# Causal attention in pairs of units, with the mask added on TensorE

### What is the reference?

```python
def attn(X):                       # X is the layer-normed x
    q, k, v = (split_heads(X @ W + b) for W, b in ((Wq, bq), (Wk, bk), (Wv, bv)))
    scores = jnp.einsum('bhqd,bhkd->bhqk', q, k) / jnp.sqrt(64.)
    scores = jnp.where(tril(ones(S, S)), scores, -jnp.inf)
    out = jnp.einsum('bhqk,bhkd->bhqd', jax.nn.softmax(scores, axis=-1), v)
    return merge_heads(out) @ Wo + bo

def ffn(x):                        # int32 weights, times 1/127
    return (silu(x @ wg.T) * (x @ wu.T)) @ wd.T

x = x + layernorm(attn(layernorm(x)))
x = x + layernorm(ffn(layernorm(x)))
```

### What was edited?

The walk takes two units at a time: both scores, then the masks of both if they are diagonal, then P times V of the two units four behind. P has six buffers, two of them in the place of xn. On a diagonal unit TensorE adds a constant 128x128 triangle of -1e30 to the scores in PSUM, one matmul of 128 columns for each head with the identity as weights, and the exp is released after that. DVE no longer multiplies a mask. At a group's end DVE copies bank 4 and ACT copies bank 5, each with a semaphore of its own. The reciprocal and the scaling of a group come 1 and 3 units later in the walk.

```diff
-        for i in range(PER_PAIR):
+        for i in range(0, PER_PAIR, 2):
             u = lo + i
-            done += cost[i]
+            done += cost[i] + cost[i + 1]
             yield ("score", u)
-            if u >= 1 and is_diag(u - 1):
-                yield ("mask", u - 1)
-            if u >= 3:
+            yield ("score", u + 1)
+            if is_diag(u):
+                yield ("mask", u)
+                yield ("mask", u + 1)
+            if u >= 4:
+                yield ("av", u - 4)
                 yield ("av", u - 3)
                 if u - 3 in GROUP_END:
                     g = GROUP_END[u - 3]
                     yield ("fin", g)
-                    due.setdefault(u + 5, []).append(("recip", g))
-                    due.setdefault(u + 11, []).append(("scale", g))
+                    due.setdefault(u + 6, []).append(("recip", g))
+                    due.setdefault(u + 14, []).append(("scale", g))
...
-        return s_p[:, 1024 * (u % 4):1024 * (u % 4 + 1)]
+        return s_p[:, 1024 * (u % 6):1024 * (u % 6 + 1)]
...
@@ TensorE
-                                  start=True, stop=True, skip_group_check=True)
+                                  start=True, stop=not is_diag(u), skip_group_check=True)
+                if not is_diag(u):
+                    m.then_inc(m_sc, 1)
+            elif ev[0] == "mask":
+                u = ev[1]
+                for i in range(2):
+                    m = pe.matmul(bank(2 * (u % 2) + i)[:, 0:128], IDT, NEVER, start=False, stop=True,
+                                  skip_group_check=True)
                 m.then_inc(m_sc, 1)
             elif ev[0] == "av":
...
-                if is_diag(u):
-                    pe.wait_ge(m_mk, DIAG_NO[u])
...
-                        pe.wait_ge(m_oc, 2 * g - 1 + i)
+                        pe.wait_ge((m_oa, m_ob)[i], g)
...
@@ ScalarE
-                if u >= 4:
-                    act.wait_ge(m_av, u - 3)
+                if u >= 6:
+                    act.wait_ge(m_av, u - 5)
...
+            elif ev[0] == "fin":
+                g = ev[1]
+                act.wait_ge(m_av, G_LAST[g] + 1)
+                if g >= 3:
+                    act.wait_ge(m_den[g % 3], 32 * (g // 3))
+                    act.wait_ge(m_on, 2 * (g - 2))
+                act.copy(oab(g, 1), bank(5)).then_inc(m_ob, 1)
...
@@ VectorE
-            if ev[0] == "mask":
-                u = ev[1]
-                v.wait_ge(m_ex, u + 1)
-                blk = p_at(u).rearrange("p (i n) -> p i n", i=2)[:, :, 0:128]
-                v.tensor_tensor(blk, blk, MASK2.rearrange("p (i n) -> p i n", i=2),
-                                ALU.mult).then_inc(m_mk, 1)
-            elif ev[0] == "qk":
+            if ev[0] == "qk":
...
-                for i in range(2):
-                    v.tensor_copy(oab(g, i), bank(4 + i)).then_inc(m_oc, 1)
+                v.tensor_copy(oab(g, 0), bank(4)).then_inc(m_oa, 1)
```

More of the change, by code:

```diff
@@ L117, in attention_walk @@
                 yield todo.pop(0)[1]
-    yield ("mask", NU - 1) if is_diag(NU - 1) else ("none",)
-    for u in range(NU - 3, NU):
+    for u in range(NU - 4, NU):
         yield ("av", u)
@@ L206, in build_program @@
     dWd = nc.dram_tensor("wd", [NHC, 128, 1024], I32, kind="ExternalInput").ap()
-    dCst = nc.dram_tensor("consts", [128, 640], BF16, kind="ExternalInput").ap()
+    dCst = nc.dram_tensor("consts", [128, 512], BF16, kind="ExternalInput").ap()
     dY = nc.dram_tensor("y", [S, D], F32, kind="ExternalOutput").ap()
@@ L218, in build_program @@
     for name, size in (("v", 49152), ("q", 32768), ("k", 8192), ("wqk", 12288), ("xt", 32768),
-                       ("wv", 8192), ("p", 8192), ("oab", 12288), ("r", 4096), ("q2", 8192),
-                       ("xs", 16384), ("xn", 4096), ("bv", 4096), ("bo", 4096), ("cst", 1280),
+                       ("wv", 8192), ("xn", 4096), ("p", 8192), ("oab", 12288), ("r", 4096), ("q2", 8192),
+                       ("xs", 16384), ("bv", 4096), ("bo", 4096), ("cst", 1024),
                        ("stg", 2048), ("junk", 2048), ("small", 2496)):
@@ L234, in build_program @@
     s_wv = sbuf("s_wv", 4096, BF16, "wv")
-    s_p = sbuf("s_p", 4096, BF16, "p")
+    s_p = sbuf("s_p", 6144, BF16, "xn")
     s_oab = sbuf("s_oab", 3072, F32, "oab")
@@ L242, in build_program @@
     s_bo = sbuf("s_bo", 1024, F32, "bo")
-    s_cst = sbuf("s_cst", 640, BF16, "cst")
+    s_cst = sbuf("s_cst", 512, BF16, "cst")
     s_stg = sbuf("s_stg", 1024, BF16, "stg")
@@ L261, in build_program @@
     IDT = s_cst[:, 0:128]
-    MASK2 = s_cst[:, 128:384]
-    ONES = s_cst[:, 384:512]
-    NEG8 = s_cst[:, 512:640]
+    NEVER = s_cst[:, 128:256]
+    ONES = s_cst[:, 256:384]
+    NEG8 = s_cst[:, 384:512]
     bq = s_small[:, 0:8]
@@ L339, in build_program @@
     m_ex = sem("exp_out")
-    m_mk = sem("mask_out")
     m_av = sem("av_pe")
-    m_oc = sem("o_copied")
+    m_oa = sem("o_a_copied")
+    m_ob = sem("o_b_copied")
     m_rc = sem("den_inv")
@@ L614, in pe_prog @@
                         bank_free[b] = (m_ex, NU)
-                    bank_free[4] = (m_oc, 2 * 32 - 1)
-                    bank_free[5] = (m_oc, 2 * 32)
+                    bank_free[4] = (m_oa, 32)
+                    bank_free[5] = (m_ob, 32)
                 b = (6 if j < 4 else 2 * (j % 2)) + h
@@ L723, in act_prog @@
                 act.wait_ge(m_sc, u + 1)
-                if u >= 4:
-                    act.wait_ge(m_av, u - 3)
+                if u >= 6:
+                    act.wait_ge(m_av, u - 5)
                 if u == 0:
-                    act.wait_ge(m_xn, NJ)
+                    act.wait_ge(m_xt, NJ)
                 if u % PER_PAIR == 0:
@@ L745, in act_prog @@
                 j = ev[1]
+                if j == 0:
+                    act.wait_ge(m_av, NU)
                 act.wait_ge(m_rb, j + 1)
@@ L897, in dve_prog @@
                 v.wait_ge(m_ib[g % 2], 32 * (g // 2 + 1))
+                v.wait_ge(m_ob, g + 1)
                 for i in range(2):
@@ L1103, in spread @@
         def spread(g):
-            sp.wait_ge(m_oc, 2 * g + 2)
+            sp.wait_ge(m_oa, g + 1)
             sp.dma_start(dDen[g, 0:1, :], oab(g, 0)[64:65, :]).then_inc(m_den[g % 3], 16)
+            sp.wait_ge(m_ob, g + 1)
             sp.dma_start(dDen[g, 1:2, :], oab(g, 1)[0:1, :]).then_inc(m_den[g % 3], 16)
@@ L1145, in sp_prog @@
             sp.wait_ge(m_yo[i], 64)
[L1148 to L1151, removed]
     G_LAST = {g: u for u, g in GROUP_END.items()}
@@ L1185 @@
     wd = np.ascontiguousarray(np.asarray(L0_ffn_w_down, np.int32).T.reshape(NHC, 128, D))
-    consts = np.zeros((128, 640), dtype=ml_dtypes.bfloat16)
+    consts = np.zeros((128, 512), dtype=ml_dtypes.bfloat16)
     consts[:, 0:128] = np.eye(128, dtype=f32)
-    keep = np.triu(np.ones((128, 128), f32))
-    consts[:, 128:256] = keep
-    consts[:, 256:384] = keep
-    consts[:, 384:512] = 1.0
-    consts[:, 512:640] = -0.125
+    consts[:, 128:256] = np.tril(np.full((128, 128), -1e30, f32), -1)
+    consts[:, 256:384] = 1.0
+    consts[:, 384:512] = -0.125
     nc = build_program()
```

### Where does the old version spend its time?

How to read it: one execution, slowest core, us unless ns; L and a number is a source line. 1 busy time by engine, 2 the same in 40 slices (tenths; PEclk the granted TensorE clock), 3 DMA queues, 4 the chain that set the end, 5 groups by cost and what they waited for, 6 DMA issues and landing times.

```text
span 1117.4 us, 15991 instructions; the slowest of 8 cores (1112.9 to 1117.4 us)
## 1 busy us (share of the span) xinstructions
PE 1011.8 (91%) x4855; PEld 413.5 (37%) x4952; DVE 410.6 (37%) x745; ACT 480.7 (43%) x554; POOL 210.8 (19%) x401
## 2 busy tenths in 40 slices
PE   3989889888988888877989999999999999999996
PEld 1433222322222222222344444444444444444442
DVE  3534354454434444443766512111111221222222
ACT  2747566656666767676665531111111111101101
POOL 3552111120202121220464410000000010101111
PEclk9899999999999999998999999999999999999999
DMA  9524101010130101141084245333333230132231
GB/s 232 170 40 69 36 21 39 11 39 11 30 68 25 36 30 30 31 159 32 11 208 161 83 82 92 60 59 59 59 57 57 39 57 1 57 113 101 89 113 57
DMA packets 35057, 76.06 MB, mean 68 GB/s; under 512 B 12768, under 2 KB 12896, under 8 KB 34720
## 3 DMA queue, kind: packets, MB, share of 16 engines
q0 software_dynamic: 11728, 35.66, 16.9%
q1 hardware_dynamic: 22816, 39.20, 10.7%
q10 hardware_dynamic: 432, 0.17, 0.1%
HBM read 87.33 MB, written 14.94 MB: 92 GB/s over the span
## 4 chain that ended last, share of the span: by engine, by line
PE 76%; DVE 7%; issue 5%; ACT 5%; DMA 4%; POOL 2%; SPq 0%; DVEq 0%; ACTq 0%; POOLq 0%
PE ps L672 15%; PE ps L648 14%; PE ps L655 14%; PE ps L589 9%; PE ps L470 8%; PE ps L569 6%; PE ps L626 4%; PE ps L458 4%; ACT s_p L732 4%; DVE s_oab L886 3%; DVE s_q L900 2%; DMA s_wv<-wv 1%; DMA s_r<-inv 1%; DVE s_small L785 1%; PE ps L510 1%
## 5 line engine op out<-in xcount | busy, mean ns | idle before, releaser
L732 ACT ACTIVATE s_p<-ps,s_small 128x1024 bf16<-128x1024 f32 (+1 forms) x320 | 307.9, 985 | 152.8 <-PE ps L569 149.1
L589 PE MATMUL ps<-s_p,s_v 128*128 128x512 bf16 (+3 forms) x617 | 176.8, 360 | 45.1 <-DVE s_oab L886 41.2
L648 PE MATMUL ps<-s_xt,s_gu 128*128 128x512 bf16 x754 | 180.0, 379 | 3.6 <-ACT s_stg L765 2.9
L655 PE MATMUL ps<-s_xt,s_gu 128*128 128x512 bf16 x751 | 180.0, 379 | 0.9
L672 PE MATMUL ps<-s_wd,s_h 128*128 128x512 bf16 x752 | 165.1, 379 | 0.8
L935 DVE TENSOR_TENSOR s_h<-s_stg,ps 128x512 bf16<-128x512 bf16 x96 | 66.1, 688 | 262.0 <-PE ps L655 238.5
L765 ACT ACTIVATE s_stg<-ps 128x512 bf16<-128x512 f32 x96 | 57.1, 595 | 240.7 <-PE ps L648 240.7
L470 PE MATMUL ps<-s_xt,s_wqk 128*128 128x512 bf16 x500 | 141.9, 387 | 0.7
L569 PE MATMUL ps<-s_q,s_k 64*128 64x512 bf16 (+3 forms) x640 | 118.3, 366 | 8.1 <-ACT s_p L732 5.9
L648 PEld LDWEIGHTS ps<-s_xt,s_gu 128*128 128x128 bf16 x768 | 75.0, 98 | 92.9 <-issue 3.2
L672 PEld LDWEIGHTS ps<-s_wd,s_h 128*128 128x128 bf16 x768 | 75.1, 98 | 90.6
(11 more groups left out here) (76 smaller groups left out, 656.5 us busy)
## 6 DMA issues: line engine op xcount, KB each, us to landing
s_gu<-wgu POOLq DMA_DIRECT2D x24, 512.0 KB, 5.3
s_xs<-x SPq DMA_DIRECT2D x16, 512.0 KB, 4.1
s_r<-inv SPq DMA_DIRECT2D x64, 128.0 KB, 2.9
y<-s_xs SPq DMA_DIRECT2D x16, 512.0 KB, 2.9
s_x<-x SPq DMA_DIRECT2D x12, 512.0 KB, 10.1
s_wd<-wd POOLq DMA_DIRECT2D x24, 256.0 KB, 5.8
s_wqk<-wqk POOLq DMA_DIRECT2D x8, 512.0 KB, 6.4
s_xb<-x POOLq DMA_DIRECT2D x8, 512.0 KB, 9.6
```

What stands on the lines that cost most here:

```text
L589: m = pe.matmul(bank(4 + i)[:, off:512], v_at(kt, c)[:, 64 * i:64 * i + 128], p_at(u)[:, 512 * i:512 * i + w], start=(u in GROUP_BEGIN), s ...
L648: m = pe.matmul(bank(bg), s_gu[:, 2048 * (hc % 4) + 128 * kc: 2048 * (hc % 4) + 128 * (kc + 1)], xt(si, kc, 0, 512), start=(kc == 0), stop ...
L655: m = pe.matmul(bank(bg + 1), s_gu[:, 2048 * (hc % 4) + 1024 + 128 * kc: 2048 * (hc % 4) + 1024 + 128 * (kc + 1)], xt(si, kc, 0, 512), sta ...
L732: act.activation(dst, src, AF.Exp, bias=nB[:, c:c + 1], scale=QSCALE).then_inc(m_ex, 1)
```

### How long did it take before?

| | |
|---|---|
| profiled execution, time | 1118.94 us |
| its span, slowest of 8 cores | 1117.4 us |
| spans of the 8 cores | 1112.9 to 1117.4 us |
| PE busy | 1011.8 us (91%) |
| ACT busy | 480.7 us (43%) |
| DVE busy | 410.6 us (37%) |
| POOL busy | 210.8 us (19%) |
| granted PE clock from 200 to 260 us, and from 460 to 520 us | 0.97 and 0.89 |

### What happened to the run time?

New time over old: 0.965, so faster.

The changed kernel takes 1080.9 us, the median of 4 runs (1079.33 to 1081.62), against 1119.4 us for the kernel before on the same chip: a ratio of 0.965 (95% interval 0.964 to 0.967), 38.5 us less.

The account below looks back on a forecast made before the run. TensorE was taken to bound attention: its sum falls 48 us (savings of 32 and 36, masks adding 20), and 20 us is given back for ScalarE: 1119 - 48 + 20 = 1091 us, 1072 to 1112 in 8 of 10 cases.

Parts of the forecast that it names:

- TensorE sets the pace of attention: Attention stage: ScalarE works 307.9 us on exps and waits 149.1 us for scores, so about 457 us, and TensorE's time counts.
- 32 us from half as many changes between 64-row and 128-row matmuls: Score matmuls in attention: one entry and exit of the form for two units saves 0.2 us x 160 = 32 us.
- 36 us from the wait for the copies: Group ends: 36 of TensorE's 41.2 us wait for bank 4 and 5 copies goes, through work between and two engines.
- 20 us for 256 mask matmuls: Diagonal units: 256 added mask matmuls of 128 columns cost TensorE 20 us, priced from 128 transposes at 9.7 us.
- 20 us given back because ScalarE gets 32 copies and its exps wait for masks: ScalarE in attention: copies 22 us, diagonal waits 51 us, chain about 381 us near TensorE's 409 us; 20 us lost.
- The other side: Score pairs: TensorE waits at each second score for the exp before, 0.4 us x 160, about 1135 us; slower given 0.09.

### Why was the prediction right in sum, and where its terms were off?

The main cause of the 38.5 us is neither the pairing nor the mask. It is that the change also moves the reciprocal and the scaling of a group to a later place in VectorE's queue. This alone, made in the kernel before, took 24.6 us off (1119.9 to 1095.3 us). Put back alone in the changed kernel, to places as early as before, it cost 15.9 us (1080.9 to 1096.8 us). What it is worth depends on what else is in place, because other parts of the change remove the same wait. Mask on TensorE, split copies and six P buffers, with the old walk and the early places, took 15.6 us off (1119.1 to 1103.5 us); on top of them the later places brought only 8.6 us (to a mean of 1094.9 us).

Before, the scaling of an earlier group (2.13 us) stood right ahead of the copies of the accumulator banks at two of the four group ends in a pair of heads. TensorE stood still for each of the two, and its granted clock fell to 0.68 and 0.75 over the next 6 us behind one, to 0.76 and 0.67 behind the other. With the later places in that kernel the copies come first, TensorE's wait for them goes from 41.2 to 25.7 us, and the mean clock of the slowest core from 0.976 to 0.990. In the changed kernel with the early places the same queue loses its time by other waits: the wait for the copies is only 1.6 us, but VectorE stands 76.2 us before transfers (11.8 us with the later places), and TensorE's wait for v evictions behind them goes from 4.7 to 13.7 us.

One path through single steps makes up the whole: the later places 24.6 us (to 1095.3 us); the new order with six P buffers, masks and copies still on VectorE and the places one score later again, 13.1 us (to 1082.2 us); mask and split copies 1.3 us (to 1080.9 us), which is nothing within the noise. The new order has several parts: two more scores between two groups, P times V four units behind, fill once in two units, and the scores side by side. Only the last was taken apart from the others, with 4.3 us in the changed kernel.

The Trainium skill, page "PSUM — Partial Sum Buffer", section "Engine vs sequencer instructions", says that VectorE's queue is strictly first in, first out. The trace of before agrees: the copy of 287.55 us began only when the scaling of 285.18 us, with which it shares no data, and a mask behind it were through.

The forecast of 1091 us came within 10 us of the time partly by luck: it put 32 us on the pairing, which was worth 4.3 us, and nothing on the places, which were worth 24.6 us alone and 15.9 us in the changed kernel.

Point by point, against the forecast of 1091 us (1072 to 1112):

- *TensorE sets the pace of attention.* Right: the gain is in that stage, 62 us to 55 us in a pair of heads with the v projection, and the stages behind it are the same length. The stage took 470 us on core 2 before (82 to 552 us) and not the 457 us added up from ScalarE's exps and their waits.
- *32 us from half as many changes between 64-row and 128-row matmuls.* The price was right, the term was not. Two units' scores side by side take 0.54 us when they don't wait, where two apart take 2 x 0.32 us and leave the form once more, about 0.1 us. But 63 waits of TensorE for exps now stand at scores (27.5 us, before 5.9 us), and a pair that waits saves nothing: it takes 0.99 us in one that the trace shows. With the scores set apart again and all else as changed the kernel took only 4.3 us more (7.7 us by the median of all core spans). Even with the 20 us that the forecast gave back for ScalarE, it had 12 us here. The Trainium skill, page "TensorEngine Tiling (Array Packing)", section "Key Properties", says that changing the tiling mode drains TensorE. The trace shows a cost that fits this, about 0.1 us each way, but not the drain itself.
- *36 us from the wait for the copies.* The size held (41.2 us to 0.3 us), the reason given did not cover it. Room at the group's end and a second engine for the copies were named; the place of the scaling was not, though it is in the diff and the order stands in VectorE's timeline of before. With the later places alone the wait fell by 15.5 us, to 25.7 us, and the time by 24.6 us. This is the step that failed: the largest single part of the gain was in two numbers of the schedule that the forecast passed over.
- *20 us for 256 mask matmuls.* Somewhat less: 0.24 us for the four of a pair of diagonal units, 15 us in 64 such pairs. With the mask put back on VectorE the kernel took 1072.8 us, so the mask's move costs 8.1 us net: the part of the change that carries its name makes the kernel slower.
- *20 us given back because ScalarE gets 32 copies and its exps wait for masks.* The size held, the cause did not. TensorE's wait at scores grew by 21.6 us (5.9 to 27.5 us), the exps wait 55.1 us for the masks in 64 waits (51 us were estimated), and 32 copies of 586 ns are 19 us (22 us). But with only the new walk, and masks and copies left on VectorE, TensorE still waited 22.1 us at scores; with masks and copies as changed and only the scores set apart it waited 7.5 us. So most of this wait comes from the scores side by side.
- *The other side: TensorE stands at the second score of every pair, 0.4 us in each of 160 pairs, about 1135 us.* This is the wait that came, but at 63 places and 27.5 us instead of 160 places and 64 us, and the later places more than made up for it.
- *What was missing: the clock.* In four of the eight pairs of heads alone the clock of 0.92 to 0.97 took some 12 us before (core 2, estimated from the lengths of the stretches), and after the change it is 1.00 there (cores 1 and 2). That is the size of the 10 us by which the forecast was too slow, but that the clock alone makes this difference is argued from the rows; no run took it apart from the waits. The Trainium skill, page "TensorE: Matmul & The Clock Gate", section "HAM oscillation — how this bites in real kernels", describes a kernel in which every wait for a transfer lowers the clock so that the next block starts at the low rate. The trace of before agrees, with waits for copies in the place of transfers: behind one of them, after 2 us in which TensorE was busy 0.31 us (458 to 460 us), the clock from 462 to 464 us is 0.50, the lower of the two levels (1.2 GHz).

### What carries over to other kernels?

Look for what stands in an engine's queue right ahead of the instruction that the critical engine waits for: moving the reciprocal and a 2 us scaling that nobody needs yet behind copies of 0.7 us that TensorE waits for took 24.6 us off, more than halving the form changes did. In a diff with several parts, price the small numbers too (here two distances in a schedule), and put a saving and the wait that it brings into the same term. Where TensorE stands still again and again, look in the trace for a slower clock behind each wait and count it along with the wait.

### What was not expected of the hardware?

- About as many waits went with a lower clock where some of them were long. With the later places in the kernel before, TensorE waited 25.7 us for the copies in 62 waits, none over 1.0 us, at a mean clock of 0.990; with the places of before it waited 41.2 us in 57 waits, up to 3.1 us long, at 0.976.
- The idle time that the profile gives ahead of a waiting score is less than what the wait costs: 0.28 us is shown where the second score started 0.67 us after the first (245.26 to 245.93) instead of the 0.22 us that a pair without a wait needs for it, because the idle time is counted from the modelled end of the first.
- The same copy of 128 x 512 from PSUM took 586 ns on ScalarE and 692 ns on VectorE.
